# Head stacks moved in transfers of both halves, all attention loads issued by SyncE, mask work behind the normalisation

**Profiler page.** The page is one execution under the profiler, slowest core; times in us unless marked ns, Lnnn a source line. Parts: engine busy times, 40 slices in busy tenths (PEclk is TensorE's granted clock), DMA queues, the critical chain, the costliest instruction groups (busy, mean ns, idle before and its releaser), DMA issues.

```text
span 508.1 us, 9617 instructions
## 1 busy us (share of the span) xinstructions
PE 471.7 (93%) x2722; PEld 321.4 (63%) x2723; DVE 284.6 (56%) x934; ACT 233.2 (46%) x522; POOL 160.1 (32%) x159
## 2 busy tenths in 40 slices
PE   6799999999999999887699999999999999999980
PEld 5667777777777776566585656566665666666560
DVE  4278989898989898975912332223332223332230
ACT  2279787878787879841002222222222222222220
POOL 5320212121212121101740444444444444444422
PEclk9999999999999999999969999999999999999997
DMA  5957474737373736000010222232222232222321
GB/s 167 250 165 247 133 253 132 254 125 257 122 260 120 242 116 216 28 31 27 0 38 15 43 41 41 42 50 52 41 41 41 43 50 52 41 42 41 46 28 21
DMA packets 37415, 50.24 MB, mean 99 GB/s; under 512 B 4944, under 2 KB 24016, under 8 KB 37392
## 3 DMA queue, kind: packets, MB, share of 16 engines
q1 hardware_dynamic: 24752, 34.23, 20.9%
q0 software_dynamic: 7824, 11.15, 13.7%
q10 hardware_dynamic: 4816, 4.59, 2.8%
HBM read 23.73 MB, written 9.44 MB: 65 GB/s over the span
## 4 chain that ended last, share of the span: by engine, by line
PE 68%; DVE 13%; issue 6%; DMA 6%; ACT 2%; POOL 2%; SPq 1%; ACTq 0%; POOLq 0%; DVEq 0%
PE bank L1138 26%; PE bank L1154 12%; PE bank L1001 6%; DVE probs L685 4%; PE bank L988 4%; PE bank L1015 3%; PE bank L1147 3%; PE bank L929 3%; PE bank L967 3%; DMA out_rows<-y,scatter_row 2%; DVE xn_b L664 2%; DMA x_in<-in_x 2%; PE bank L1128 2%; POOL fields L478 1%; DVE probsT L693 1%
## 5 line engine op out<-in xcount | busy, mean ns | idle before, releaser
L1138 PE MATMUL bank<-w_sb,rowsT 128*128 x312 | 147.3, 596 | 0.8 <-ACT rowsT L602 0.7
L524 ACT ACTIVATE probs<-probs,neg_max 128x256 f32<-128x256 f32 x256 | 113.8, 502 | 9.3 <-DVE neg_max L685 8.9
L880 DVE TENSOR_TENSOR hid<-bank,sig 128x512 f32<-128x512 f32 x39 | 27.0, 691 | 147.1 <-ACT sig L594 147.1
L462 POOL DMA_INDIRECT out_rows<-y,scatter_row x39 | 61.9, 1586 | 128.3 <-DVE y L887 119.3
L685 DVE CUSTOM_DVE_ANT_0 probs<-bank,penalty 128x256 f32<-128x256 f32 x256 | 95.3, 417 | 12.1 <-PE bank L988 8.3
L602 ACT ACTIVATE rowsT<-bank 128x256 f32<-128x256 f32 x39 | 14.9, 383 | 155.9 <-PE bank L1128 155.9
L1138 PEld LDWEIGHTS bank<-w_sb,rowsT 128*128 128x128 f32 x312 | 55.6, 191 | 43.0 <-issue 41.6
L1001 PE MATMUL bank<-ident,probs 128*128 128x128 f32 x512 | 78.7, 279 | 0.0
L1154 PE MATMUL bank<-w_sb,hidT 128*128 x312 | 73.8, 380 | 0.9 <-ACT hidT L598 0.9
L1001 PEld LDWEIGHTS bank<-ident,probs 128*128 128x128 f32 x512 | 59.2, 143 | 17.2 <-issue 10.1
L1154 PEld LDWEIGHTS bank<-w_sb,hidT 128*128 128x128 f32 x312 | 56.5, 191 | 7.6 <-issue 1.6
(11 more groups left out here) (135 smaller groups left out, 500.3 us busy)
## 6 DMA issues: line engine op xcount, KB each, us to landing
w_sb<-in_L_ffn_W SPq DMA_DIRECT2D x24, 512.0 KB, 4.9
q_stack<-q_parts SPq DMA_DIRECT2D x62, 128.0 KB, 2.3
k_stack<-k_parts SPq DMA_DIRECT2D x60, 128.0 KB, 2.3
out_rows<-x_res SPq DMA_DIRECT2D x8, 256.0 KB, 2.2
xn_rows<-xn_b SPq DMA_DIRECT2D x8, 256.0 KB, 2.5
c_in<-in_ctx ACTq DMA_DIRECT2D x7, 256.0 KB, 4.9
x_in<-in_x ACTq DMA_DIRECT2D x7, 256.0 KB, 5.0
mask_in<-in_mask_BxS_ik ACTq DMA_DIRECT2D x7, 128.0 KB, 6.0
```

What stands on the lines that cost most here:

```text
L462: pool.indirect_dma_start(out=out, out_offset=bass.IndirectOffsetOnAxis(ap=scatter_row[:, j:j + 1], axis=0), in_=y[j % 2][:, :], in_offset ...
L524: ins = act.activation(probs[:, n % NSM, t, :], probs[:, n % NSM, t, :], ACT.Exp, bias=neg_max[:, n % NSM, t:t + 1], scale=-1.0)
L1138: ins = pe.matmul(dst[par][:, :], rowsT[:, par, k * P:(k + 1) * P], w[:, bass.ds(e * (KC * H) + k * H, H)], start=k == 0, stop=k == KC - 1)
```

**Old kernel.**

| | before |
|---|---|
| median of 3 runs | 511.44 us (510.54 to 513.02) |
| the profiled execution's own time | 509.89 us |
| its span | 508.1 us |
| PE busy | 471.7 us (93%) |
| VectorE busy | 284.6 us (56%) |
| ScalarE busy | 233.2 us (46%) |
| GpSimd busy | 160.1 us (32%) |
| q_stack<-q_parts, issued by SyncE | 62 transfers of 128 KB, 2.3 us to landing |
| k_stack<-k_parts, issued by SyncE | 60 transfers of 128 KB, 2.3 us to landing |

**Task.**

```python
x = x + tanh(g_xattn[0]) * xattn(layernorm(x), ctx_1024, ctx_1024, mask, Wq, Wk, Wv)
x = x + tanh(g_ffn[0]) * ffn(layernorm(x), Wg, W1, W2, W3)

def xattn(q, k, v, v_mask, Wq, Wk, Wv):      # 8 sequences of 256 x 256, 16 heads of depth 16
    wq, wk, wv = heads(q @ Wq), heads(k @ Wk), heads(v @ Wv)
    scores = einsum('bhqd,bhkd->bhqk', wq, wk) / sqrt(16)
    scores = scores - (1 - v_mask) * 1e9 - causal * 1e9
    return merge(einsum('bhqk,bhkd->bhqd', softmax(scores), wv))

def ffn(x, Wg, W1, W2, W3):                  # 8 experts, 256 -> 512 -> 256, the best two per token
    top_vals, top_idx = top_k(x @ Wg, 2)
    weights = one_hot(top_idx) weighted with softmax(top_vals)
    return sum over e of ((silu(x @ W1[e]) * (x @ W2[e])) @ W3[e]) * weights[..., e]
```

**Patch.**

- A stack is filled with four transfers of 256 KB, each from all 128 partitions, instead of eight of 128 KB from one half of the partitions each. In the first round GpSimd issues none of them; before, it issued six of sixteen.
- ScalarE issues no loads. SyncE issues the context's load at the start of its round, and the loads of x and of the mask after the store of xn2 and ahead of the experts' weights. The conditions for the loads are the same.
- Where a sequence is also being computed, GpSimd makes key_pen and the penalty only when the next sequence's normalisation (xn_made) is done.

```diff
-        def stack(engine, parities, dst, parts, copies, part, done):
-            for parity in parities:
-                for r in copies:
-                    rows = slice(64 * parity + r, 64 * (parity + 1), 4)
-                    engine.dma_start(dst[rows, :, :].bitcast(fp32).rearrange("p i s -> p (i s)"),
-                                     parts[part][64 * parity:64 * (parity + 1), :, :].bitcast(fp32)
-                                     .rearrange("p k s -> p (k s)")).then_inc(done, 16)
+        def stack(engine, dst, parts, copies, part, done):
+            for r in copies:
+                engine.dma_start(dst[r:P:4, :, :].bitcast(fp32).rearrange("p i s -> p (i s)"),
+                                 parts[part][:, :, :].bitcast(fp32).rearrange("p k s -> p (k s)")).then_inc(done, 16)
...
 # SyncE
-            def one_round(b, par, prev=True, now=True, nxt=True):
+            def one_round(b, par, prev=True, now=True, nxt=True, ahead=True):
+                if ahead:
+                    passed(c_full, b + 2)
+                    load_c(sp, b + 2)
                 if nxt:
-                    parities = range(2) if now else range(1)
                     passed(k_upper, b + 2)
-                    stack(sp, parities, k_stack[1 - par], k_parts, (0, 2), 0, k_stacked)
+                    stack(sp, k_stack[1 - par], k_parts, (0, 2), 0, k_stacked)
                     passed(k_out, b + 2)
-                    stack(sp, parities, k_stack[1 - par], k_parts, (1, 3), 1, k_stacked)
+                    stack(sp, k_stack[1 - par], k_parts, (1, 3), 1, k_stacked)
...
                 if nxt:
                     passed(q_upper, b + 2)
-                    stack(sp, parities, q_stack[1 - par], q_parts, (0, 1), 0, q_stacked)
+                    stack(sp, q_stack[1 - par], q_parts, (0, 1), 0, q_stacked)
                     passed(q_out, b + 2)
-                    stack(sp, range(2), q_stack[1 - par], q_parts, (2, 3), 1, q_stacked)
+                    stack(sp, q_stack[1 - par], q_parts, (2, 3), 1, q_stacked)
                 if prev:
                     sp.wait_ge(xn2_made, QT * b)
                     sp.dma_start(xn_t[before].rearrange("o p t d -> (o p) t d"), xn2_b[:, :, :]).then_inc(xn2_stored, 16)
+                if ahead:
+                    passed(xn_made, QT * (b + 2))
+                    passed(x_copied, b + 2)
+                    passed(key_pen_made, b + 2)
+                    load_x(sp, b + 2)
+                    load_mask(sp, b + 2)
                 if nxt:
                     if not now:
-                        sp.wait_ge(q_stacked, STACK - Q_POOL)
+                        sp.wait_ge(q_stacked, STACK)
                     load_expert(b + 1)
...
 # GpSimd
                     pool.wait_ge(loaded_mask, 16 * (q + 1))
                     pool.sem_inc(passed_pool, 1)
+                    if now:
+                        pool.wait_ge(xn_made, QT * (q + 1))
+                        pool.sem_inc(passed_pool, 1)
                     pool.tensor_scalar(key_pen[:, :], mask_in[:, :], -NEG, NEG, ALU.mult, ALU.add).then_inc(key_pen_made, 1)
...
-                    if not now:
-                        pool.wait_ge(k_upper, 1)
-                        stack(pool, (1,), k_stack[0], k_parts, (0, 2), 0, k_stacked_pool)
-                        pool.wait_ge(k_out, 1)
-                        stack(pool, (1,), k_stack[0], k_parts, (1, 3), 1, k_stacked_pool)
-                        pool.wait_ge(q_upper, 1)
-                        stack(pool, (1,), q_stack[0], q_parts, (0, 1), 0, q_stacked_pool)
...
 # ScalarE
-                    if n == LOAD_C and ahead:
-                        act.wait_ge(c_full, b + 2)
-                        load_c(act, b + 2)
-                    if n == (LOAD_X if now else QUERIES[0]) and ahead:
-                        act.wait_ge(xn_made, QT * (b + 2))
-                        act.sem_inc(passed_act, 1)
-                        act.wait_ge(x_copied, b + 2)
-                        act.sem_inc(passed_act, 1)
-                        act.wait_ge(key_pen_made, b + 2)
-                        act.sem_inc(passed_act, 1)
-                        load_x(act, b + 2)
-                        load_mask(act, b + 2)
...
 # TensorE
                 if n == 0:
-                    pe.wait_ge(q_stacked, STACK * b + STACK - Q_POOL)
-                    pe.wait_ge(k_stacked, STACK * b + STACK - K_POOL)
-                    pe.wait_ge(q_stacked_pool, Q_POOL)
-                    pe.wait_ge(k_stacked_pool, K_POOL)
+                    pe.wait_ge(q_stacked, STACK * (b + 1))
+                    pe.wait_ge(k_stacked, STACK * (b + 1))
```

More of the change, by code:

```diff
@@ L198, in padded_heads @@
             return ap[:, :].rearrange("p (h c) -> p h c", c=HP)
-        passed_dve, passed_pool, passed_sp, passed_act = sem("passed_dve"), sem("passed_pool"), sem("passed_sp"), sem("passed_act")
+        passed_dve, passed_pool, passed_sp = sem("passed_dve"), sem("passed_pool"), sem("passed_sp")
         const_made = sem("const_made")
@@ L218, in flamingo_moe @@
         q_stacked, k_stacked = sem("q_stacked"), sem("k_stacked")
-        q_stacked_pool, k_stacked_pool = sem("q_stacked_pool"), sem("k_stacked_pool")
         v_full, v_out = sem("v_full"), sem("v_out")
@@ L256, in flamingo_moe @@
         STEPS = HEADS
-        LOAD_C, LOAD_X = 1, 13
-        STACK = 16 * 2 * 4
-        Q_POOL, K_POOL = 16 * 2, 16 * 4
+        STACK = 16 * 4
         LAG = 3
@@ L360, in _ @@
             one_round(0, 0, prev=False)
-            rounds(sp, one_round, 1, B - 2)
-            one_round(B - 1, 1, nxt=False)
-            one_round(B, 0, nxt=False)
+            rounds(sp, one_round, 1, B - 4)
+            one_round(B - 3, 1)
+            one_round(B - 2, 0, ahead=False)
+            one_round(B - 1, 1, nxt=False, ahead=False)
+            one_round(B, 0, nxt=False, ahead=False)
             sp.wait_ge(scattered, 16 * TILES)
@@ L535, in copy_group, with one_round @@
                 act.activation(outT[:, g, :], ps_O[:, 0:S], ACT.Copy).then_inc(o_out, 1)
-            def one_round(b, par, prev=True, now=True, nxt=True, ahead=True):
+            def one_round(b, par, prev=True, now=True, nxt=True):
                 for n in range(STEPS):
@@ L583, in _ @@
             one_round(B - 3, 1)
-            one_round(B - 2, 0, ahead=False)
-            one_round(B - 1, 1, nxt=False, ahead=False)
-            one_round(B, 0, now=False, nxt=False, ahead=False)
+            one_round(B - 2, 0)
+            one_round(B - 1, 1, nxt=False)
+            one_round(B, 0, now=False, nxt=False)
             act.wait_ge(diff_made, 1)
```

**After the run.** Faster: a run takes 1.5% less time than it did.

The changed kernel takes 504.5 us (median of 4 runs, 503.23 to 505.84) against 511.19 us before: ratio 0.9853, interval 0.9821 to 0.9885 (the two medians alone give 0.9869), 6.7 us faster by the medians. The two profiled executions have spans of 502.7 and 508.1 us, 5.4 us apart; the one of the kernel before (509.89 us) was faster than each of the four timed runs beside it (510.54 to 513.02 us).

The account below looks back on a forecast made before the run. The prediction took the attention to be bound by TensorE and the expert stage to be untouched. It took 1.7 us at the start plus 1.1 us in the rounds, 2.8 us, from 511.4 us: 508.6 us, range 506.2 to 511.2.

Parts of the forecast that it names:

- 1.7 us at the start: Start: first scores wait for the last piece of q_stack; its earlier landing was taken to win 1.7 us.
- TensorE sets the pace of the attention: Attention: bound by TensorE, so DMA and ScalarE work is off the path unless TensorE waits for it.
- ScalarE's freed issue time: Rounds: issue time freed on ScalarE was priced at nothing, since TensorE sets the pace.
- Four larger q transfers: Start: SyncE issues four instead of six, at 0.6 to 0.85 us each, the last about 2 us earlier.
- At most 2.2 us can be won here: Start: TensorE's filler products end at 19.43 us in any case, which caps the gain at 2.2 us.
- I take about 1.1 us of the 3.7 us that TensorE waits for the normalised x: Rounds: nine waits; x before the weights and GpSimd's mask work out of the way win back about 1.1 us.
- x ahead of the weights: Rounds: x took 5.0 us to land beside the weights; moving them behind it was part of the 1.1 us.
- The way to the other side: Late x holds TensorE another 0.6 us in each of seven rounds, start wins nothing: 515.6 us; chance of slower 0.08.

**Why the prediction was right in the start's wait and wrong in the sum.**

The prediction said 508.6 us (506.2 to 511.2), by 1.7 us at the start and 1.1 us in the rounds; the kernel took 504.5 us against 511.19.

The 6.7 us have two causes, about equally large, and each pays in full only with the other. One is GpSimd's mask work, which ran beside VectorE's normalisation of the next sequence and now runs behind it: with that one order put back, the changed kernel took 509.08 us, 4.6 us more. The other is the earlier landing of the first stacks, with the clock that no longer falls behind the wait for them: with the transfers and the loads put back and the mask's order kept, the kernel took 509.02 us, 4.5 us more. The traces say the same of the stretch from ScalarE's copy of the first queries' upper part to the end of the sixth round. It took 159.82 us before, 158.51 us with the mask's order alone, 158.51 us with all but the mask's order, and 154.24 us with both: 1.3 us for each alone and 5.6 us together.

- TensorE sets the pace of the attention, and ScalarE's freed issue time is worth nothing: no run speaks against it. With ScalarE's loads put back the first round stayed at 20.60 us; the five rounds behind it lost 0.8 us in the trace, in three rounds in which VectorE waited 0.47 to 0.78 us for x, which landed late.
- Four larger q transfers need no longer to issue than small ones, so the last leaves about 2 us earlier: right. They took 0.63 us each against 0.85, and the first scores came 6.80 instead of 9.08 us after ScalarE's copy of the first queries' upper part, 2.28 us less; in plain time 19.90 instead of 21.64 us, since this execution reached that copy 0.54 us later. That is close to the 1.7 us of the sum. But the size of the transfers isn't needed for most of it: with the small ones put back and the loads still behind the stacks, the scores came 7.25 us after the copy.
- "At most 2.2 us can be won here": this bound failed, and it is the step that failed most. It counted the wait for the first stacks and not what came behind it, so the sum had nothing for the rest of the first round, which fell from 22.38 to 20.60 us (1.78 us). In the old kernel's trace the clock was granted at 0.60 from 24 to 28 us after the gap of 2.21 us, and eight key products took 3.66 us; without the gap they took 1.99 us at clock 1.00. Taken away alone, this cost paid nothing: with the gap filled by more filler products (matmuls whose results nobody uses), the old kernel took 511.51 us beside 511.93, because TensorE then waited 2.03 us for the normalisation.
- "I take about 1.1 us of the 3.7 us that TensorE waits for the normalised x": GpSimd's mask work was the right mechanism, the size too small. The five rounds alone went from 25.59 to 25.28 us each, 1.53 us. In the first round, with the stacks already early, the old order costs 2.75 us (23.35 against 20.60 us): a wait of 2.04 instead of 0.65 us, and a clock of 0.57 behind it. The summed waits were read from the old kernel, whose slow keys hid part of this delay. The row to read was that of the normalisation itself: 706 ns a half on average with x, 405 ns with the same shape elsewhere, one half at 1239 ns. The Trainium skill (SBUF — State Buffer, section "SBUF: two separate sides") says that GpSimd and some VectorE instructions share a pair of ports as an exclusive lock, and that the loser blocks for the whole instruction. The traces fit that, though no run tests the lock itself: a normalisation of 0.73 us took 1.56 us where GpSimd's penalty of 1.28 us ran beside it, 2.11 us where a GpSimd copy of 0.68 us followed the penalty, and 0.73 us in every round where the penalty ran behind.
- x ahead of the weights was given a share of that 1.1 us. With the mask late and the transfers and loads left as they were, the rounds took 25.30 us, nearly all of the gain; x landing in 2.8 instead of 5.0 us moved them only in the kernel with larger transfers and ScalarE's loads, by the 0.8 us above.
- The way to the other side, x landing later behind SyncE's stacks and holding the normalisation in each round: it didn't occur. x was issued at 16.55 instead of 10.02 us in the first round, and the statistics that read it at 21.97 us did not wait.

The sum by the traces is 2.28 + 1.78 + 1.53 + 0.36 - 0.54 = 5.4 us. The other 1.3 us of the medians' difference lies between executions of the same kernel: the profiled one of the kernel before was faster than all timed ones beside it, and its first eight key products took 2.00 us where those of other executions took up to 3.78. How the 1.3 us divide was not measured.

**What to carry to other kernels.**

A wait that a trace shows is no bound on what its removal is worth. It can be worth more, where a clock falls behind it (1.67 us on eight products here), and nothing, where the next delay stands right behind it (511.51 us with the gap filled alone). Look at the granted clock after each gap of TensorE, and at which input would be late next. Where an instruction's mean is above that of the same shape elsewhere (706 against 405 ns here), look at what another engine runs beside it, and move that work if nobody waits for it. Parts of a change can each be worth little alone and more together: in the traced stretches 1.3 us for the mask's order alone, 1.3 us for all else, 5.6 us for both. The medians point the same way (2.7, 2.9 and 6.7 us), but their 1.1 us of surplus is within the intervals.

**What the runs showed of the hardware.**

Gaps of nearly the same length did and did not lower TensorE's clock: behind waits of 2.04, 2.21 and 2.51 us it was granted at 0.50 to 0.71 in stretches of 2 us, behind one of 2.03 us at 1.00 throughout (0.50 is the lower of the clock's two levels). What decides between them is not shown. And the first eight key products, 7 us after the start, took 2.00, 2.00, 2.52, 2.73, 3.01, 3.04, 3.78 and 3.78 us in the eight traces, though the granted clock read 1.00 in that stretch; these 1.8 us of spread come before any of the changed work and are as large as most effects studied here, so the stretches above were measured from an event behind them.
